# Six chunks instead of five in an eight-core CIN tower, with chunk 0's field rows brought to their partitions by TensorE

## The diff under test

The chunks become six, of 16, 16, 32, 32, 16 and 16 rows. For chunk 0, ScalarE issues five DMAs that bring the gathered rows, from partitions that hold (field, batch row) pairs, to 39 partitions with one field each (x_nat), and ScalarE and VectorE split them in two fp32r halves. TensorE multiplies 0/1 matrices (picks, an added input of 39 x 1024 numbers) with both halves, which writes the self rows and the seven shifted tiles into PSUM banks that are free at that time. VectorE forms chunk 0's layer-0 products from there. x_nat is also stored to DRAM in one DMA for the quad loads of chunk 0. All jobs of chunk 0 in layer 0 are of kind N, as before. The rows of later chunks go through DRAM as before. Eleven gathers of later chunks follow chunk 0's five before GpSimd's first split (nineteen in the kernel before), and the rest are put between the splits of jobs from the first on. TensorE's matmuls on the first weights ahead of chunk 0 are 5 instead of 10. The pieces of layer 2's weights are loaded between the shifted rows and the quads of chunk 1, and are split after layer 1 of chunk 0.

```diff
--- before.py
+++ after.py
@@ -37,7 +37,7 @@
-ROWS = (16, 32, 32, 32, 16)
+ROWS = (16, 16, 32, 32, 16, 16)
 CHUNKS = len(ROWS)
@@ -62,7 +62,7 @@
-FIRST_PIECES, MID_PIECES = 2, 5
+FIRST_PIECES = 2
@@ -76,8 +76,13 @@
-SHIFT_ENDS = [(2, T0 - 1, T0) if c == 1 else (T0 - 1, T0) for c in range(CHUNKS)]
+SHIFT_ENDS = [(T0 - 1, T0)] * CHUNKS
 SELF_LOADS = 2
+PICKS = 1 + T0
+PICK_SHIFT = 1
@@ -98,17 +103,19 @@
     [
-        "0N2 4N2 2N2 6N1",
-        "0N2 2Q2 4N2 6N1",
+        "0N2 2N2 4N2 6N1",
+        "0N2 2N2 4N2 6N1",
         "0Q2 2N2 4N2 6N1",
         "2Q2 4S2 0Q2 6N1",
+        "0Q2 2Q2 4N2 6N1",
         "4Q2 0Q2 2S2 6N1",
...
     [
-        "0N2 2S2 8N2 18N2 12Q2 10Q2 14Q2 4N2 6S2 16Q2",
-        "4Q2 0N2 12S2 10Q2 2S2 14Q2 6N2 8Q2 16S2 18N2",
+        "0N2 2S2 8N2 12N2 18N2 10S2 4Q2 14Q2 6Q2 16Q2",
+        "4Q2 0N2 12S2 10Q2 2N2 14Q2 6N2 8Q2 16S2 18N2",
         "0Q2 6Q2 2N2 10Q2 18S2 16Q2 12Q2 8S2 4Q2 14N2",
         "0Q2 2Q2 6Q2 10N2 14N2 12S2 16Q2 18Q2 8S2 4Q2",
+        "0Q2 2Q2 14N2 16Q2 18Q2 6N2 12N2 10Q2 8S2 4Q2",
         "0Q4 14N2 16Q4 6N2 12N2 10Q2 8S2 4Q2",
@@ -131,14 +139,14 @@
-WARM_UP = 10
-LATE_AT = 9
-GATHERS_AHEAD = 19
-GATHERS_FROM = 2
-GATHERS_EVERY = (0, 1, 1, 1, 1)
+WARM_UP = 5
+LATE2_AT = 1
+GATHERS_AHEAD = 11
+GATHERS_FROM = 0
+GATHERS_EVERY = (0, 1, 1, 1, 1, 1)
@@ -290,12 +299,29 @@
+        assert PICKS * P + COLS[0] <= T0 * CH
+        picks_in = x_shift[0:F, 0:PICKS * P]
+        x_nat = x_shift[0:F, PICKS * P:PICKS * P + COLS[0]]
+        spare = [z_hi[PSPLIT][i][0:F].rearrange("p t n -> p (t n)") for i in (4, 3)]
+        assert PICKS == 2 * CH // P and 2 * COLS[0] <= CH
+        x_hi, x_lo = spare[1][:, 0:COLS[0]], spare[1][:, COLS[0]:2 * COLS[0]]
+        def pick(k):
+            return spare[0][:, k * P:(k + 1) * P]
...
+        shift_banks = [ps[1], ps[2], h[0], h[1]]
+        assert [(j.t0, j.n, j.kind) for j in jobs[0][0]] == [(0, 2, NAT), (2, 2, NAT), (4, 2, NAT), (6, 1, NAT)]
@@ -339,7 +373,7 @@
-        STORES = [GATHERS[0] if c == 0 else 3 for c in range(CHUNKS)]
+        STORES = [1 if c == 0 else 3 for c in range(CHUNKS)]
         TOP_LOADS = 8
@@ -400,6 +434,7 @@
             sp.dma_start(w0_b, w0b).then_inc(w0_in, 16)
+            sp.dma_start(picks_in, picks).then_inc(picks_loaded, 16)
             sp.dma_start(ids_rest[:], ids).then_inc(ids_in, 16)
@@ -410,18 +445,6 @@
-            def store_gather(c, m):
-                piece = emb[c][:, m * D:(m + 1) * D]
-                row0 = m * FIELDS_AT_ONCE[c]
-                if m < WRAPPED[c]:
-                    sp.dma_start(rows_of_gathers(c, row0, P, [F * COLS[c], 2]),
-                                 piece.rearrange("p (o d) -> p o d", o=1).broadcast_to([P, 2, D])
-                                 ).then_inc(x_stored[c], 16)
-                else:
-                    parts = LAST_PARTS[c] if m == GATHERS[c] - 1 else P
-                    sp.dma_start(rows_of_gathers(c, row0, parts), piece[0:parts]).then_inc(x_stored[c], 16)
@@ -479,21 +502,17 @@
-            for m in range(GATHERS[0]):
-                sp.wait_ge(emb_first_in[m], 16)
-                store_gather(0, m)
-            for piece in pieces[FIRST_PIECES:MID_PIECES]:
+            sp.wait_ge(x_nat_in, 16 * GATHERS[0])
+            sp.dma_start(x_rows(0, 0, (1, F)), x_nat).then_inc(x_stored[0], 16)
+            for piece in pieces[FIRST_PIECES:W_PIECES]:
                 load_w(*piece)
             sp.wait_ge(x_stored[0], 16 * STORES[0])
-            load_self(0)
-            load_shift(0)
             load_quad(0)
-            gathered_to_dram(1)
-            for piece in pieces[MID_PIECES:]:
-                load_w(*piece)
@@ -501,6 +520,9 @@
                 load_shift(c)
+                if c == 1:
+                    for piece in pieces[W_PIECES:]:
+                        load_w(*piece)
@@ -509,8 +531,7 @@
             for c in range(1, CHUNKS):
-                if c > 1:
-                    gathered_to_dram(c)
+                gathered_to_dram(c)
                 fetch(c)
@@ -586,9 +607,30 @@
+            def rows_in(m):
+                fields = min(FIELDS_AT_ONCE[0], F - m * FIELDS_AT_ONCE[0])
+                row0 = m * FIELDS_AT_ONCE[0]
+                act.wait_ge(emb_first_in[m], 16)
+                act.dma_start(x_nat[row0:row0 + fields, :].rearrange("f (b d) -> f b d", d=D),
+                              emb[0][0:fields * ROWS[0], m * D:(m + 1) * D]).then_inc(x_nat_in, 16)
+            def round_picks():
+                act.wait_ge(picks_loaded, 16)
+                nc.scalar.activation(spare[0][:, 0:PICKS * P], picks_in, ACT.Copy).then_inc(picks_made, 1)
+            def round_x():
+                act.wait_ge(x_nat_in, 16 * GATHERS[0])
+                nc.scalar.activation(x_hi, x_nat, ACT.Copy).then_inc(x_hi_made, 1)
+            def copy_self0():
+                act.wait_ge(self_spread, 1)
+                nc.scalar.activation(x_self[:, 0:COLS[0]], self_ps[:, 0:COLS[0]], ACT.Copy).then_inc(self_made, 1)
...
-                act.wait_ge(x_self_in, SELF_LOADS * 16 * (c + 1))
+                act.wait_ge(x_self_in, SELF_LOADS * 16 * c)
                 nc.scalar.activation(self_ps[:, 0:COLS[c]], x_self[:, 0:COLS[c]], ACT.Copy).then_inc(self_made, 1)
@@ -636,15 +678,20 @@
-            round_w(split_early)
+            round_w(split0)
+            round_picks()
+            for m in range(GATHERS[0]):
+                rows_in(m)
+            round_x()
+            copy_self0()
+            round_w(split1a)
+            round_w(split1b)
             act.wait_ge(biases_in, 16)
-            copy_self(0)
-            round_w(split_late)
             relu_h(0, 0)
+            split_hi(splits(1, 0)[0], 0)
             relu_h_turned(0, 0)
-            for j in splits(1, 0)[:EARLY]:
+            for j in splits(1, 0)[1:EARLY]:
                 split_hi(j, 0)
-            round_w(split_last)
@@ -654,6 +701,8 @@
                     split_hi(j, c)
+                if c == 0:
+                    round_w(split2)
                 for j in splits(0, c + 1):
@@ -766,9 +815,14 @@
                             dve.wait_ge(self_made, c + 1)
-                        g = [j.t0 < end for end in SHIFT_ENDS[c]].index(True)
-                        dve.wait_ge(x_shift_in[c][g], 16 * (1 if SHIFT_ENDS[c][g] == T0 else 3))
-                        x, other = tiles_of(x_shift, c)[:, j.t0:j.t0 + j.n, :], self_ps
+                        if c == 0:
+                            dve.wait_ge(shift_made, 1)
+                            x = shift_banks[k][:, 0:j.n * COLS[0]].rearrange("p (t n) -> p t n", n=COLS[0])
+                        else:
+                            g = [j.t0 < end for end in SHIFT_ENDS[c]].index(True)
+                            dve.wait_ge(x_shift_in[c][g], 16 * (1 if SHIFT_ENDS[c][g] == T0 else 3))
+                            x = tiles_of(x_shift, c)[:, j.t0:j.t0 + j.n, :]
+                        other = x_self if c == 0 else self_ps
                     else:
@@ -799,12 +853,15 @@
-            split_w(split_early)
+            split_w(split0)
+            dve.wait_ge(x_hi_made, 1)
+            nc.vector.tensor_tensor(x_lo, x_nat, x_hi.bitcast(F32), ALU.subtract).then_inc(x_lo_made, 1)
             layer(0, 0)
-            split_w(split_late)
+            split_w(split1a)
+            split_w(split1b)
             for c in range(LAST):
-                layer(1, c, {SUM2_AT[0]: lambda: sum_2(c - 1)} if c else {LATE_AT: lambda: split_w(split_last)})
-                layer(0, c + 1, {SUM01_AT[0]: lambda: sum_01(c - 1)} if c else {})
+                layer(1, c, {SUM2_AT[0]: lambda: sum_2(c - 1)} if c else {})
+                layer(0, c + 1, {SUM01_AT[0]: lambda: sum_01(c - 1)} if c else {LATE2_AT: lambda: split_w(split2)})
                 if c < LAST - 1:
@@ -844,6 +901,8 @@
                         at, terms = s_at[layer, j.t0], [(w, part(z_hi, j, c)) for w in (w_hi, w_lo)]
+                        if layer == 1 and c == 0:
+                            pe.wait_ge(w_split_made, split_tiles.index((layer, j.t0 + j.n - 2, 2)) + 1)
                         pe.wait_ge(hi_made[j.kind], j.number + 1)
@@ -852,7 +911,11 @@
                                               start=first and n == 0, stop=last and n == len(tiles) - 1)
-                    if what != "hi":
+                    if layer == 0 and c == 0:
+                        if k == len(order) - 1:
+                            mm.then_inc(z_used[NAT], len(order))
+                    elif what != "hi":
                         mm.then_inc(z_used[j.kind], 1)
@@ -876,19 +939,33 @@
+            def spread(bank, k0, n):
+                for i in range(n):
+                    to = bank[:, i * COLS[0]:(i + 1) * COLS[0]]
+                    nc.tensor.matmul(to, pick(k0 + i), x_hi, start=True, stop=False)
+                    mm = nc.tensor.matmul(to, pick(k0 + i), x_lo, start=False, stop=True)
+                return mm
+            pe.wait_ge(picks_made, 1)
+            pe.wait_ge(x_hi_made, 1)
```

(30 more changed lines are left out.)

## The computation

```python
e = jnp.stack([tbl_0[ids[:, 0]], ..., tbl_38[ids[:, 38]]], axis=1)        # 1024 x 39 x 16

def _cin(x, Ws, bs):                                                      # HIDDEN = [128, 128, 128]
    F0 = x.shape[1]; h = x; outs = []; n = len(Ws)
    for i, (W, b) in enumerate(zip(Ws, bs)):
        L = W.shape[-1]; Fk = h.shape[1]
        Wr = W.reshape(F0, Fk, L)
        z = jnp.einsum('bfd,bgd->bfgd', x, h)
        cur = jax.nn.relu(jnp.einsum('bfgd,fgl->bld', z, Wr) + b[None, :, None])
        if i != n - 1:
            h = cur[:, :L // 2]; direct = cur[:, L // 2:]
        else:
            direct = cur
        outs.append(direct)
    return jnp.concatenate(outs, axis=1).sum(-1)

h = jnp.concatenate([_cin(e, [W0, W1, W2], [b0, b1, b2]), dense_ctx], axis=1)
h = jnp.maximum(h @ W_top1 + b_top1, 0.0)
h = jnp.maximum(h @ W_top2 + b_top2, 0.0)
y = h @ W_top3
```

## Where the time went without the edit

| | before |
|---|---|
| time, median of 3 | 202.85 us (202.05 to 206.07) |
| time of the profiled execution | 204.06 us |
| span of its slowest core (core 5) | 202.3 us |
| spans of its 8 cores | 191.7 to 202.3 us |
| TensorE matmul busy | 168.6 us (83%) |
| VectorE busy | 144.5 us (71%) |
| ScalarE busy | 118.8 us (59%) |
| GpSimd busy | 148.6 us (73%) |
| DMA | 24.08 MB in 17374 packets, 119 GB/s on average |
| chain that ended last, by engine | PE 56%, DMA 23%, SPq 8%, issue 5%, ACT 4%, DVE 3% |

### One profiled run, no edit

How to read it: one execution, slowest core, us unless ns; L and a number is a source line. 1 busy time by engine, 2 the same in 40 slices (tenths; PEclk the granted TensorE clock), 3 DMA queues, 4 the chain that set the end, 5 groups by cost and what they waited for, 6 DMA issues and landing times.

```text
span 202.3 us, 2110 instructions; the slowest of 8 cores (191.7 to 202.3 us)
## 1 busy us (share of the span) xinstructions
PE 168.6 (83%) x690; PEld 117.9 (58%) x690; DVE 144.5 (71%) x169; ACT 118.8 (59%) x178; POOL 148.6 (73%) x99
## 2 busy tenths in 40 slices
PE   0199127886099999759999999999999989999995
PEld 0044025773057966434566686676658846987994
DVE  0243031994395899197999799899999596999710
ACT  2133202681197776075868947997967698599411
POOL 3877775084089999455979999399799747998910
PEclk9999957699759999967999999999999999999999
DMA  4859997879997099998469998154900330000000
GB/s 68 258 80 177 193 187 85 235 214 176 225 194 102 4 197 179 169 202 160 42 134 193 203 209 167 25 124 92 221 18 0 105 115 0 2 0 3 0 0 0
DMA packets 17374, 24.08 MB, mean 119 GB/s; under 512 B 11686, under 2 KB 13502, under 8 KB 16372
## 3 DMA queue, kind: packets, MB, share of 16 engines
q1 hardware_dynamic: 16083, 23.61, 55.8%
q0 software_dynamic: 1280, 0.33, 3.1%
HBM read 23.35 MB, written 0.58 MB: 118 GB/s over the span
## 4 chain that ended last, share of the span: by engine, by line
PE 56%; DMA 23%; SPq 8%; issue 5%; ACT 4%; DVE 3%; POOL 1%; DVEq 0%; ACTq 0%
PE ps_layer L853 50%; DMA x_shift<-x_rows 11%; DMA x_quad<-x_rows 6%; DMA emb<-table,table_rows 3%; SPq L465 2%; DMA x_rows<-emb 2%; SPq L455 2%; ACT z_hiQ L587 2%; PE ps_layer L868 1%; PE ps_layer L870 1%; ACT h_turned L612 1%; DVE z_pool L749 1%; DVE z_nat L749 1%; SPq L456 1%; DMA ids_first<-first_ids 1%
## 5 line engine op out<-in xcount | busy, mean ns | idle before, releaser
L542 POOL TENSOR_TENSOR z_loQ<-z_pool,z_hiQ 128x1024 fp32r<-128x1024 f32 (+1 forms) x53 | 108.4, 2075 | 32.7 <-ACT z_hiQ L587 32.3
L587 ACT ACTIVATE z_hiQ<-z_pool 128x1024 fp32r<-128x1024 f32 (+1 forms) x53 | 48.6, 927 | 32.6 <-DVE z_pool L749 31.2
L853 PE MATMUL ps_layer<-z_nat,w_all 128*128 128x512 f32 (+2 forms) x142 | 58.0, 540 | 9.9 <-DVE z_nat L749 9.9
L853 PE MATMUL ps_layer<-z_hiQ,w_hi 128*128 128x512 f32 (+1 forms) x112 | 42.0, 387 | 11.3 <-ACT z_hiQ L587 11.3
L534 POOL DMA_INDIRECT emb<-table,table_rows x40 | 39.2, 981 | 9.0 <-issue 7.8
L853 PEld LDWEIGHTS ps_layer<-z_nat,w_all 128*128 128x128 f32 (+1 forms) x142 | 29.1, 213 | 26.1 <-issue 14.0
L853 PE MATMUL ps_layer<-z_hiQ,w_lo 128*128 128x512 f32 (+1 forms) x112 | 38.7, 357 | 0.0
L853 PE MATMUL ps_layer<-z_loQ,w_hi 128*128 128x512 f32 (+1 forms) x112 | 33.1, 395 | 0.1
L853 PEld LDWEIGHTS ps_layer<-z_hiQ,w_hi 128*128 128x128 f32 x112 | 21.6, 193 | 18.3 <-ACT z_hiQ L587 10.7
L853 PEld LDWEIGHTS ps_layer<-z_loQ,w_hi 128*128 128x128 f32 x112 | 19.5, 189 | 7.4 <-issue 4.5
L853 PEld LDWEIGHTS ps_layer<-z_hiQ,w_lo 128*128 128x128 f32 x112 | 21.8, 194 | 3.6 <-issue 1.0
(11 more groups left out here) (57 smaller groups left out, 170.4 us busy)
## 6 DMA issues: line engine op xcount, KB each, us to landing
x_quad<-x_rows SPq DMA_DIRECT2D x6, 640.0 KB, 17.4
x_quad<-x_rows SPq DMA_DIRECT2D x6, 576.0 KB, 17.4
w_all<-w SPq DMA_DIRECT2D x8, 320.0 KB, 6.0
x_shift<-x_rows SPq DMA_DIRECT2D x4, 468.0 KB
x_shift<-x_rows SPq DMA_DIRECT2D x2, 936.0 KB
x_quad<-x_rows SPq DMA_DIRECT2D x4, 320.0 KB, 7.6
x_quad<-x_rows SPq DMA_DIRECT2D x4, 288.0 KB, 6.9
emb<-table,table_rows POOLq DMA_INDIRECT x40, 5.9
```

The lines of the kernel that those rows point to most:

```text
L542: nc.gpsimd.tensor_tensor(part(z_lo, j, c), z_of(j, c), part(z_hi, j, c).bitcast(F32), ALU.subtract).then_inc(lo_made[PSPLIT], 1)
L587: nc.scalar.activation(part(z_hi, j, c), z_of(j, c), ACT.Copy).then_inc(hi_made[j.kind], 1)
L853: mm = nc.tensor.matmul(bank, w[0:rows, at + t, :], z[:, t, :], start=first and n == 0, stop=last and n == len(tiles) - 1)
```

## Forecast, written ahead of the run

TensorE was taken to bound the kernel from about 98 us on, waiting before that for rows going through DRAM; 6 + 9.8 - 3, about 13 us off 202.85, gave 190 us, range 183 to 198 us.

## Timing with the edit

Run time went up by 7.6%.

The changed kernel takes 217.41 us (median of 4, 216.2 to 218.07), the kernel before 202.45 us (median of 4): 1.0756 times as long, 95% interval 1.067 to 1.0842. That is 15.0 us more, where 13 us less were forecast. The profiled execution took 217.0 us; the spans of its cores are 206.8 to 215.2 us. Most of these times rest on three or four executions each.

A forecast was written before the change was run, and what follows sets the result against it.

The forecast's parts named there:

- "less 3 us" for the sixth chunk: On GpSimd and ScalarE: some 2 us of added fixed costs, plus a third microsecond for a possible new wait for chunk 2.
- The step on the start: Chunk 0's start: gathers land at 10.56 us; move to x_nat, rounding and matmuls let layer 0 begin near 18 us.
- The quads' landing: Chunk 0's quads, issued sooner with fewer bytes ahead, land at 29 us, 6 us earlier, for its first layer-1 product.
- The step on the waits for halves: TensorE's three waits for halves, 11.3 us together: chunk 1's shifted rows land behind chunk 0's layer 1, about 1.5 us stays.
- The rival named for "slower": Chunk 2's shifted rows still take 11.7 us, halved jobs cost GpSimd more; new waits of 18 us give 208 us; chance 0.03.

## Looking back

### Why the prediction was wrong

The forecast was 190 us from 202.85: 6 us from an earlier layer 1 of chunk 0, 9.8 us from waits for high halves that would go, less 3 us for a sixth chunk. Measured were 217.41 us against 202.45, 1.0756 times.

**The main cause** is where the change leaves the gathers: it gives GpSimd more to do where it has no slack. A sixth chunk adds jobs (66 low halves on GpSimd, 53 before) and halves others, whose low halves cost 1.28 us on half the columns against 2.37. The 40 gathers stay at 0.96 us each, and only 16 instead of 24 of them were done before the first low half; the other 24 stand one between every two. GpSimd then needs 2.4 us for a small job and 3.5 us for a large one, and TensorE, busy 25.00 of 25 us between 100 and 125 us before, is busy 20.56 us there with GpSimd busy 24.09. Leaving the 24 late gathers out of the changed kernel (plain loads in their place) brought it from 217.41 to 209.01 us, some 8 of the 15.0 us; leaving the 16 late ones out of the kernel before changed nothing (0.9952 times, 0.9887 to 1.0018). These 8 us hold a second effect of the same gathers: chunk 2's last four were issued at 44 to 52 us, though GpSimd was idle from 24.1 to 42.5, so that chunk's shifted rows landed at 76.3 us and VectorE waited 6.0 us. The two effects were not taken apart. With none left out but eight more moved into the idle time, cores 4 to 7 ended at 194.8 to 206.6 us in place of 206.1 to 213.1; the kernel as a whole gained nothing (216.52 us), as cores 0 to 3 then began layer 0 at 32.6 to 38.9 us. The Trainium skill ("DMA: Bandwidth & Descriptors", SWDGE vs HWDGE vs iDMA) says that descriptors of DMAs issued from GpSimd are computed by software on it. The trace agrees in so far as a gather keeps GpSimd busy for 0.96 us; what GpSimd does in them it does not show.

The relus of layer 1 give the same account of the whole. On its slowest core the changed kernel reaches chunk 0's at 51.95 us, 4.0 us ahead of the kernel before (55.97), and the one that completes row 96 at 150.77 us. The kernel before completes row 80 at 125.94 and row 112 at 159.69, so row 96 at about 142.8 by halving: 8 us are lost by then, 12 of them between rows 16 and 96 against the 4 gained. From there to the end it is 64.4 us against 59.5.

**The step that failed first: "less 3 us" for the sixth chunk.** Six chunks with chunk 0 through DRAM, as in the kernel before, took 208.2 us against 200.6: about 8 us, not 3. It costs the same in both places tried: moved from the end to the third place it took 209.55 us, 1.0393 times. At the end it lengthens the tail by an estimated 5 us (64.4 against 59.4 us from row 96 on, half a 32-row stage of the kernel before taken for its rows 96 to 112). In the changed kernel with its gathers held back until TensorE had spread the rows, the same move took the time from 216.3 and 217.6 us to 211.3. In the tail the chain runs through ScalarE's relus, which shrink only from 0.65 to 0.44 us when the columns halve, and then through GpSimd. Two windows of the changed kernel's tail:

```profile
177.10:186.30 9.20, 7.11 (x46) 5.64 (x45) 6.01 (x10) 8.81 (x18) 5.07 (x5) 1.00 0.38 119
...
198.60:206.10 7.50, 6.90 (x53) 6.38 (x51) 4.63 (x9) 3.56 (x7) 7.41 (x5) 1.00 0.01 3
```

ScalarE is busy 8.81 of 9.2 us in the one and GpSimd 7.41 of 7.5 us in the other. At the front GpSimd again has hardly any slack: 22.04 of 23.1 us for a chunk of 16 rows that should take half of 34.3.

**The step on the start.** Layer 0 near 18 us came true on cores 4 to 7 (18.8 to 20.2 us) and not on cores 0 to 3 (26.3 to 27.5 us). The quads' landing, forecast for 29 us, came close where the start was on time: on core 5 VectorE's first product from them begins at 27.8 us and layer 1 at 28.6. What failed is that these microseconds were added to the end. With the gathers held back until TensorE had spread the rows, all cores started by 20 us and the kernel took 216.3 and 217.6 us; with no later gathers at all it took 209.05 us, against 209.01 with eleven of them. The gain is waited away in chunks 1 and 2: the change put the loads of layer 2's weights behind chunk 1's shifted rows and their splits ahead of chunk 1's second product, and it starts GpSimd's jobs with more gathers still to do. The new start with the five chunks and the gathers of the kernel before took 211.97 us, 1.0564 times. With its 24 gathers in a row cores 0 to 3 started at 27.8 to 37.5 us, and cores 1 and 3 ended last, at 208.2 to 210.5 us; but cores 4 to 7, on time at 17.8 to 19.3 us, ended at 198.9 to 203.3 us and gained nothing either.

**The step on the waits for halves.** Of 11.3 us only 1.5 were to stay; 6.9 stayed, and 10.4 us of waits for GpSimd came (9.8 to 12.0 us on all eight cores, 0.3 at most before). The 11.3 us were also those of one core: in the kernel before, cores 5 and 7 wait 11.3 and 10.4 us for high halves and end at 202.3 and 201.2 us, the other six wait 2.2 to 6.1 us and end at 191.7 to 199.0. So 9.8 us could not have come off the slowest core's time, as the next core would have set it. I had read the waits as waits for transfers alone and given GpSimd and ScalarE together 2 us for the sixth chunk, though GpSimd's row for 100 to 125 us before stood at 23.56 of 25 us.

**The rival named for "slower"**, at 208 us and with a chance of 0.03, had the mechanism: new waits for chunk 2's rows, and halved jobs that cost GpSimd more. It left out the gathers between the jobs, and the measured time is 9 us above it.

Of the 15.0 us, some 8 are the late gathers' by a run and 5 the tail's by the stages of the traces; the 5 are not measured on top of the 8 by a run of their own. The last 2 us are not accounted for. Why the early start arrives nowhere is argued from the waits at chunks 1 and 2 and not isolated.

### What to carry to other kernels

Before a chunk is split, count what each engine pays per instruction and not per column: the engine that was at 94% of a stage (23.56 of 25 us) becomes the bound, however idle it is on average (73% of the span). Fixed-cost work such as gathers belongs in that engine's idle time, all of what the next large chunk needs, before its regular jobs begin; but not in front of a semaphore on which the start depends, as cores 0 to 3 show below. No run here had both, the gathers held until TensorE had spread the rows and 19 of them ahead. A start that comes earlier is worth only what the next two or three waits let through, so they have to be walked as well, with the loads and splits that the change moves into them.

### What the runs showed of the hardware

On cores 0 to 3, and never on cores 4 to 7, a semaphore raised by TensorE reached VectorE or ScalarE many microseconds late when GpSimd issued gathers in a row around it. In the kernel before, layer 0's matmuls ended at 31.0 us on core 3 and ScalarE's relu, which waits for nothing else, began at 38.8; on core 5 the two are 0.04 us apart. In the changed kernel, with 16 gathers in a row, the delay was 7.3 to 8.3 us on cores 0 to 3 and 0.11 us on cores 4 to 7; with 24 in a row it was 9.8 to 19.5 us over two kernels; with the gathers held until after the semaphore, or left out, 0.11 us on cores 0 to 3 too. The Trainium skill ("Advanced Engine Details and Errata", Miscellaneous Facts) puts the reading of a semaphore's value from a sequencer at 50 to 100 ns; the cores 4 to 7 agree with that order, and on cores 0 to 3 the measurement decides. Why these four cores differ was not found.

Whether it costs time depends on what comes behind. In the changed kernel it cost nothing at the end (216.3 and 217.6 us with the gathers held, 217.41 as it stands); with 24 gathers in a row cores 1 and 3 began layer 0 at 34.6 to 38.9 us and ended last. It also costs clock: on core 3 of the changed kernel TensorE was idle from 19.2 to 28.3 us, the granted clock was 0.54 from 28.2 to 34.6 us, that is the level of 1.2 GHz for nearly all of it, and layer 0's 14 matmuls took 6.28 us; on core 5, after 0.86 us of idle time, it was 1.00 (2.4 GHz) and they took 3.48.
